# Experts' pairs in steps of two from the first step on

### Which function is being tuned?

```python
# x: 1024 tokens x 256; 64 experts, inner width 176, 6 experts for each token
h = silu(einsum('th,eih->tei', x, experts_w1))
y = einsum('tei,ehi->teh', h, experts_w2)
routed_out = einsum('teh,te->th', y, combine)   # combine: 6 nonzero weights for each token
x = layernorm(x + routed_out + shared_out)
```

### What does the change do?

The first two pairs and pairs 28 and 29 are taken as steps of two. There are 17 groups in place of 19. The turn of the second group, which follows the first group's up work, takes two pairs; two waits of TensorE ahead of the down work are one step earlier.

```diff
-GROUPS = [1, 1] + [2] * 13 + [1] * 4
+GROUPS = [2] * 15 + [1] * 2
...
                 if s >= 2:
-                    if s == 3:
+                    if s == 2:
                         pe.wait_ge(sh_y_used, TT)
-                    if s >= 4:
+                    if s >= 3:
                         pe.wait_ge(y_copied, 2 * firsts[s - 1] - 4)
                     for j in pairs[s - 2]:
                         down_first(j)
...
                 if s == 1:
-                    turn_x(1)
+                    for j in pairs[1]:
+                        turn_x(j)
```

### Where does the old version spend its time?

How to read it: one execution, slowest core, us unless ns; L and a number is a source line. 1 busy time by engine, 2 the same in 40 slices (tenths; PEclk the granted TensorE clock), 3 DMA queues, 4 the chain that set the end, 5 groups by cost and what they waited for, 6 DMA issues and landing times.

```text
span 243.0 us, 4115 instructions
## 1 busy us (share of the span) xinstructions
PE 198.3 (82%) x1365; PEld 161.6 (67%) x1365; DVE 122.5 (50%) x379; ACT 97.8 (40%) x198; POOL 126.6 (52%) x123
## 2 busy tenths in 40 slices
PE   1999998988899999749999999999999999910000
PEld 1877686876677788538888888888888877600000
DVE  1346699999995752543333222233333213056794
ACT  2245678649576610002244444333334445410234
POOL 4051124577777777762435565566655567783000
PEclk9999999999999999979999999999999999975555
DMA  6999999999943335794999999999999662658914
GB/s 235 358 428 434 424 430 379 379 405 413 410 175 144 129 128 196 214 336 148 306 391 397 391 397 380 384 390 375 395 396 393 253 225 79 208 156 332 333 38 138
DMA packets 30216, 73.63 MB, mean 303 GB/s; under 512 B 4600, under 2 KB 15466, under 8 KB 28528
## 3 DMA queue, kind: packets, MB, share of 16 engines
q1 hardware_dynamic: 24240, 57.72, 64.3%
q0 software_dynamic: 5376, 14.56, 15.8%
q10 hardware_dynamic: 576, 1.05, 1.1%
HBM read 46.70 MB, written 28.70 MB: 310 GB/s over the span
## 4 chain that ended last, share of the span: by engine, by line
PE 53%; POOL 17%; DMA 11%; DVE 8%; issue 7%; ACT 2%; SPq 1%; ACTq 0%; POOLq 0%; DVEq 0%
POOL slot_rows L386 16%; PE bank L862 12%; PE bank L876 11%; PE bank L628 7%; PE bank L882 7%; PE bank L869 7%; PE bank L847 6%; DMA part_rows<-shared_mem,rid 3%; DMA xg<-slot_rows 2%; DMA shared_mem<-part_rows 2%; DMA xT<-x_t 2%; DMA slot_rows<-x,slot 2%; DVE bst L1220 1%; DVE base L1218 1%; DVE base L1212 1%
## 5 line engine op out<-in xcount | busy, mean ns | idle before, releaser
L424 POOL DMA_INDIRECT part_rows<-shared_mem,rid x64 | 65.4, 1021 | 46.9 <-ACT shared_mem L580 32.6
L386 POOL DMA_INDIRECT slot_rows<-x,slot x48 | 49.5, 1032 | 18.7 <-issue 14.3
L1180 DVE COPY shared_mem<-bank 128x512 f32<-128x512 f32 x32 | 22.0, 688 | 67.9 <-PE bank L847 67.9
L572 ACT ACTIVATE shared_mem<-bank 128x384 f32<-128x384 f32 x32 | 15.0, 492 | 77.4 <-PE bank L869 77.4
L628 PE MATMUL bank<-xT,win 128*128 128x256 f32 x160 | 38.0, 393 | 4.9 <-DMA xT<-x_t 4.9
L628 PEld LDWEIGHTS bank<-xT,win 128*128 128x128 f32 x160 | 30.8, 196 | 10.5 <-DMA xT<-x_t 4.9
L580 ACT ACTIVATE shared_mem<-bank,wts 128x256 f32<-128x256 f32 x64 | 25.4, 474 | 3.7 <-issue 0.9
L862 PE MATMUL bank<-shared_mem,w1s 128*128 128x128 f32 x192 | 24.9, 282 | 1.2 <-DVE shared_mem L1180 1.2
L862 PEld LDWEIGHTS bank<-shared_mem,w1s 128*128 128x128 f32 x192 | 23.5, 198 | 1.7 <-issue 1.7
L727 PE MATMUL bank<-x1T,guw 128*128 128x256 f32 (+1 forms) x96 | 23.0, 384 | 1.5 <-ACT shared_mem L468 0.8
L876 PE MATMUL bank<-w2s,shared_mem 128*128 128x256 f32 x96 | 23.4, 381 | 0.0
(11 more groups left out here) (145 smaller groups left out, 264.6 us busy)
## 6 DMA issues: line engine op xcount, KB each, us to landing
slot_rows<-xg SPq DMA_DIRECT2D x1, 10752.0 KB, 33.6
xg<-slot_rows SPq DMA_DIRECT2D x32, 336.0 KB, 6.1
w2s<-w SPq DMA_DIRECT2D x24, 384.0 KB, 8.0
w1s<-w SPq DMA_DIRECT2D x24, 352.0 KB, 6.0
hsh<-w SPq DMA_DIRECT2D x4, 384.0 KB, 7.2
hsh<-w SPq DMA_DIRECT2D x4, 352.0 KB, 5.7
win<-w_in SPq DMA_DIRECT2D x5, 256.0 KB, 7.0
xT<-x_t ACTq DMA_DIRECT2D x4, 256.0 KB, 5.7
```

The costliest lines, as they stand in the source:

```text
L386: nc.gpsimd.indirect_dma_start(rows_dram, bass.IndirectOffsetOnAxis(ap=slot[:, n:n + 1], axis=0), x1[:, t, :], None, bounds_check=last_slo ...
L424: nc.gpsimd.indirect_dma_start(part_dram, bass.IndirectOffsetOnAxis(ap=rid[:, e:e + 1], axis=0), ysb[:, e % U, :], None, bounds_check=last ...
L1180: v.tensor_copy(xgT[:, j % UP, :], bank[j % 2][:, 0:2 * D]).then_inc(xt_copied, 1)
```

### How long did it take before?

| What | Before |
|---|---|
| median of three runs | 244.69 us (244.37 to 246.01) |
| the profiled execution's own time | 244.79 us |
| its span in the profile | 243.0 us |
| TensorE matmuls busy | 198.3 us (82%) |
| GpSimd busy | 126.6 us (52%) |
| VectorE busy | 122.5 us (50%) |
| ScalarE busy | 97.8 us (40%) |
| mean granted TensorE clock | 0.937 |
| scatter of slot rows (line 386), 48 | 49.5 us busy |
| put of part rows (line 424), 64 | 65.4 us busy |

### What was expected?

It took the fourth pair's rows, then TensorE, to bound the experts' stage, and GpSimd's puts its end. From -2.5 us at the start and +1.3 us at the end, -1.2 us, it forecast 243.5 us, range 241.8 to 245.4.

### Faster or slower?

Change in run time: +0.48%.

The changed kernel takes 245.82 us (median of 42 executions, 244.03 to 248.93) beside 245.15 us for the kernel before (42 executions, 242.40 to 247.82). The means of all executions are 245.90 and 245.15 us: 0.8 us slower, with a 95% interval of about 0.2 to 1.3. The ratio is 1.0048, with a 95% interval of 1.0026 to 1.0070: 1.2 us slower, between 0.6 and 1.7.

A forecast was written before the change was run, and what follows sets the result against it.

The forecast's parts named there:

- 2.5 us gained at the start: Experts' stage start: after 108.52 us one full step is left before the turn of pairs 6 and 7, 115.14 not 117.65.
- 1.3 us lost at the end: GpSimd's last puts: the last twelve start at 204.04 us, the last at 218.12 where today's undisturbed start is 216.83.
- a full step of 6.62 us: TensorE's step of two pairs, 124.27 - 117.65 us before the change, expected to run from 108.52 to 115.14.
- The sum of the prediction: Start of the experts' stage: 108.52 + 6.62 = 115.14 us for the turn of pairs 6 and 7.
- the stretch that the prediction expected to stay: Last puts: VectorE's adds stretch them, 3.03 us for one, and this was expected to stay.
- TensorE ends 0.49 us earlier: End of the experts' stage: fewer steps save TensorE about 0.5 us, but GpSimd sets the end there.
- this way to the other side: Start: rows of pairs 4 and 5 land only at 112.33 us, the full step ends 1.3 us late; 247.3 us total.

### Why was the prediction wrong?

The prediction was 243.5 us, 1.2 us faster: 2.5 us gained at the start, 1.3 us lost at the end. Measured was slower, by 1.2 us by the ratio (1.0048, 1.0026 to 1.0070) and by 0.8 us by the means of all executions. The main cause of the loss is the end: with pairs 28 and 29 in one step, GpSimd gets four experts' results at once where it needs 1.28 us for each put, and the last put starts 1.83 us later (103.13 us after the turn of pairs 6 and 7, not 101.30). The start gives back only part of that.

**The gain at the start, 2.5 us, is the term that failed.** The prediction let a full step of 6.62 us begin as soon as pair 3 was turned, without asking when the rows of pairs 4 and 5 land, though that step begins with their turns, and without asking which clock TensorE would have in it. In the changed kernel pair 3's turn ends at 108.28 us, and TensorE then waits 1.26 and 0.83 us for those two loads; the turn of pair 5 starts at 111.03. In the kernel before these rows landed at 108.2 and 109.1 us and were turned at 112.26 without a wait; TensorE had used the time to take pair 1 up and pair 0 down. The change does the up work of pair 1 earlier, but puts the next step's work (pairs 2 and 3 up, 0 and 1 down) behind the wait. It also has the two loads issued earlier, at 102.63 and 103.09 us and not at 103.41 and 103.92, but they land later: the one for pair 5 takes 7.9 us and not 5.2.

Over four traces with the first two pairs joined, the turn of pairs 6 and 7 starts 18.2 us after the first turn on average (16.97 to 19.90), over three with the old start 19.2 us (18.75 to 19.85): a gain of about 1.0 us, with a spread wider than itself. The sum of the prediction puts the turn of pair 5 at 108.52 + 0.51 = 109.03 us, 10.4 us after the first turn; in the four traces it starts 10.65, 10.79, 11.70 and 12.10 us after it, 0.9 us later on average. From there to the turn of pairs 6 and 7 the sum leaves 6.1 us; the four, in the same order, take 7.29, 6.18, 6.18 and 7.80 us, about 0.75 us more on average. So the rows make up a little over half of the 1.6 us that are missing, and the rest comes behind them. With the start alone changed the kernel took 0.9978 and 0.9989 of the time before in two series, a gain by median and mean in both, though each interval holds 1 (0.9931 to 1.0024 and 0.9938 to 1.0040).

**That rest is almost all TensorE's clock.** In the kernel before the granted clock also falls in this stretch (0.84 from 104 to 108 us, 0.73 from 108 to 112), and the prediction counted the joined step as one of the later steps, at 1.00. These are windows of 4 us (length, busy time of TensorE, its weight loads, VectorE, ScalarE and GpSimd, then the granted clock as a share of 2.4 GHz, DMA share, GB/s), first of the changed kernel, then of the kernel with the start alone changed:

```profile
108.00:112.00 4.00, 1.90 (x12) 1.43 (x11) 3.12 (x18) 0.00 (x0) 0.94 (x1) 0.88 0.87 298
112.00:116.00 4.00, 4.00 (x22) 3.89 (x22) 0.85 (x4) 0.00 (x0) 0.00 (x0) 0.69 0.82 278
```

```profile
108.00:112.00 4.00, 2.27 (x17) 1.56 (x16) 3.05 (x13) 0.00 (x0) 1.46 (x2) 1.00 0.84 284
112.00:116.00 4.00, 4.00 (x33) 3.52 (x34) 1.29 (x8) 0.00 (x0) 0.00 (x0) 1.00 0.94 318
```

TensorE stood idle for about as long in both (busy 1.90 and 2.27 of 4 us), but only in the first does the clock fall to 1.2 GHz, for part of each window (0.88 and 0.69 on average). There the 16 matmuls of the up work take 3.16 us and not 1.95, 1.2 us more, and the turn ahead of them 1.12 and not 0.66. A second trace of the whole change has the fall too (0.68 and 0.89 in these windows), a second one of the start alone does not (1.00 and 1.00). The order of work up to here is the same in all four; why the clock falls in two of them stays open.

**The loss at the end, 1.3 us, had the right mechanism, and its size held in part by luck.** The prediction moved the last put by the queue's own pace and took all that follows as unchanged. Undisturbed, the last put would start two puts after the one at 216.78, at 219.34 us, 100.51 us after the turn of pairs 6 and 7; in the kernel before it is 215.55 + 1.28 = 216.83, 99.25 us after it. That is 1.26 us, as predicted. The rest, 0.57 us, is the stretch that the prediction expected to stay. VectorE's adds start 1.89 us after the last weighing has begun, in both kernels; with a longer backlog they stretch the third and the second put from the end, so both stretches now lie ahead of the last put's start: 2.62 us there, 2.05 us before. TensorE ends 0.49 us earlier, as predicted, and that only lets the adds start that much sooner.

What the stretched third put costs is seen in the chain of waits of the changed kernel and then of the one with the start alone changed:

```profile
216.78 6.43 DMA part_rows<-shared_mem,rid
223.23 0.32 SPq L358
223.60 7.75 DMA shared_mem<-part_rows
...
231.44 2.30 DVE base L1213
```

```profile
215.59 8.21 DMA part_rows<-shared_mem,rid
223.81 4.85 DMA shared_mem<-part_rows
...
228.75 2.30 DVE base L1213
```

The loads of the parts wait for the landing of certain puts, and the sync engine issues them in order, 1 MB each. Changed kernel first, then start alone:

```profile
217.94 0.32 SPq L358 DMA_DIRECT2D win<-part_rows  x1
...
223.23 0.32 SPq L358 DMA_DIRECT2D hsh<-part_rows  x1
223.60 0.44 SPq L358 DMA_DIRECT2D shared_mem<-part_rows  x1
224.30 0.92 SPq L358 DMA_DIRECT2D xtok<-part_rows  x2
```

```profile
216.57 0.32 SPq L358 DMA_DIRECT2D win<-part_rows  x1
217.14 0.32 SPq L358 DMA_DIRECT2D hsh<-part_rows  x1
...
223.81 0.32 SPq L358 DMA_DIRECT2D shared_mem<-part_rows  x1
225.35 0.79 SPq L358 DMA_DIRECT2D xtok<-part_rows  x2
```

With the end as it was, the load into `hsh` goes out at 217.14 and only two loads are left after the late puts. In the changed kernel it waits until 223.23 for the stretched put to land, so three loads, 3 MB, go out within 2 us; the one into `shared_mem` takes 7.75 us and not 4.85, and the add that waits for it starts 112.61 us after the turn of pairs 6 and 7, where it is 111.13 us with the start alone changed and 110.83 us in the kernel before.

In these two profiled executions nothing of the 1.83 us is given back behind the last put: from there to VectorE's last operation it is 20.35 us in the changed kernel and 20.39 before. Other traces give some back. It is 20.09 to 20.35 us in the three with pairs 28 and 29 joined and 20.39 to 21.15 us in three with the last four pairs one by one. From the turn of pairs 6 and 7 to VectorE's last operation the first three take 123.3 us on average, 1.35 us of late rows taken off, and the others 122.0 us. By that the end costs 1.3 us, the predicted figure, but as 1.83 us ahead of the last put less about 0.5 us behind it, and the prediction had 1.26 us of the first and nothing of the second.

Three measurements show that the end decides. With the end taken further, all steps of two and the old start, the kernel took 1.0124 of the time before (1.0053 to 1.0195). On the same chip the whole change took 246.41 us and the start alone 244.20 us, and the end is all in which those two differ: 2.2 us by the medians, 2.3 by the means (about 1.1 to 3.5), 1.4 by the means without the four longest executions. And the distance from the turn of pairs 6 and 7 to the last put is 101.30 us in the kernel before and 101.29 us in both traces of the start alone, 103.13 us in two of the three with 28 and 29 joined, and 104.48 us in the third, 1.35 us of it late rows. A series with the end alone changed was inconclusive in time (0.9996, 0.9949 to 1.0044), although its trace shows the same 103.13 us.

**The sum.** Between 1.3 and 1.8 us lost less about 1.0 us gained is 0.3 to 0.8 us slower, where 0.8 us (0.2 to 1.3) was measured by the means and 1.2 us (0.6 to 1.7) by the ratio. The stages give the sign and most of the size; how the start's share falls out in a given execution stays open. The prediction did name this way to the other side, that the rows of pairs 4 and 5 land only at 112.33 us, and priced it at 247.3 us; they let the last of these turns start at 111.03 us.

### What carries over to other kernels?

When a step is moved ahead of a wait, look up the landing of every load that the next step opens with: a wait that ended second may end first once the work is reordered. Joining steps ahead of a slower engine with its own queue saves changeovers on the busy engine and lengthens the queue's tail (here 0.49 us saved on TensorE, and the last put 1.83 us later); at the end of a pipeline hand the results over in pieces as small as that engine's rate can take. Where a second engine's work starts on the last result and slows the queue, a longer queue means that it stretches more of what still stands in it (0.57 us more here).

### What did the runs show of the hardware?

A put of GpSimd that meets an add of VectorE (128x2048, float32, both inputs in SBUF) ends about 0.85 us after an add's end; without an add its row is 0.97 us long. In the changed kernel the adds run from 216.19 to 218.48 and from 218.52 to 220.81, and the stretched puts end at 216.78 + 2.55 = 219.33 and 219.63 + 2.02 = 221.65; in the kernel before the same sums give 0.86 and 0.85 us. The Trainium skill, in "SBUF — State Buffer", section "SBUF: two separate sides", says that the port pair that VectorE and GpSimd share is an exclusive lock, which a VectorE operation with two SBUF inputs that starts first holds for the whole instruction against a GpSimd operation that reads SBUF. The trace agrees for the add that runs when the put begins: no put ends before that add. But the next add, which starts 0.04 us later, does not hold the put up, and takes the same 2.29 us while the put ends inside it; no run here shows why.

The row of a put is not its landing: the one at 216.78 has 2.55 us in the timeline, and the chain of waits has 6.43 us until its landing releases the sync engine. The Trainium skill, in "Perfetto Trace Analysis", section "DMA Instruction — SWDGE (GPSIMD)", says that the profiled end of such a DMA is the end of descriptor generation and not of the movement; the trace agrees.

In two of the traces a load of 336 KB of rows took 10.99 and 11.12 us, where the median of such loads in the same traces is 7.1 and 9.2 us. With the step before each, late rows cost TensorE 1.35 and 1.5 us there. What held them stays open.
